# Reciprocals of the value sums by Newton steps on GpSimd in place of VectorE's reciprocal

## The edit

VectorE no longer computes the reciprocals. GpSimd does, in its own stream: a first guess from the bit pattern of the sum (the pattern taken as an integer, times -1, plus a constant), and then four Newton steps of three instructions each, y <- y (2 - s y), every one waiting for the instruction before it. These are thirteen instructions on 128 x 64 elements, eight `tensor_tensor` and five `tensor_scalar`.

```diff
-            def invert(s):
-
-                wait(dve, o_summed, s)
-                nc.vector.reciprocal(inv_sum[:, :], o_sum[:, 1, :]).then_inc(inv_ready, 1)
...
-            def step(i, t, sums=True, between={}):
+            def step(i, t, between={}):
...
-                    if c == CHUNKS - 2 and sums:
-                        invert(u - 2)
                     max_chunk(u, t, c)
...
-            for s in range(UNITS - 2, UNITS + 1):
-                invert(s)
...
+            def invert(s):
+
+                done = (1 + 3 * INV_STEPS) * (s - 1) + 1
+                total = o_sum[:, 1, :]
+                nc.gpsimd.tensor_scalar(inv_sum[:, :].bitcast(I32), total.bitcast(I32), -1.0, INV_MAGIC, ALU.mult, ALU.add).then_inc(inv_ready, 1)
+                for n in range(INV_STEPS):
+                    wait_alone(pool, inv_ready, done + 3 * n, pool_turns)
+                    nc.gpsimd.tensor_tensor(inv_rest[:, :], total, inv_sum[:, :], ALU.mult).then_inc(inv_ready, 1)
+                    wait_alone(pool, inv_ready, done + 3 * n + 1, pool_turns)
+                    nc.gpsimd.tensor_scalar(inv_rest[:, :], inv_rest[:, :], -1.0, 2.0, ALU.mult, ALU.add).then_inc(inv_ready, 1)
+                    wait_alone(pool, inv_ready, done + 3 * n + 2, pool_turns)
+                    nc.gpsimd.tensor_tensor(inv_sum[:, :], inv_rest[:, :], inv_sum[:, :], ALU.mult).then_inc(inv_ready, 1)
+                wait_alone(pool, inv_ready, done + 3 * INV_STEPS, pool_turns)
...
                 wait_alone(pool, o_stored, DMA * (s - 1), pool_turns)
-                wait_alone(pool, inv_ready, s, pool_turns)
+                invert(s)
                 nc.gpsimd.tensor_tensor(o_out[:, :], o_sum[:, 0, :], inv_sum[:, :], ALU.mult).then_inc(o_scaled, 1)
```

More of the change, by code:

```diff
@@ L42 @@
 PBUFS = 16
+INV_MAGIC = float(0x7ef31200)
+INV_STEPS = 4
 STBUFS = 3
@@ L167, in build @@
         inv_sum = sb("inv_sum", [P, QW])
+        inv_rest = sb("inv_rest", [P, QW])
         o_out = sb("o_out", [P, QW])
@@ L902, in place_tokens @@
                 nc.vector.tensor_copy(slots[:, :], top[:, :]).then_inc(slots_ready, 1)
-            step(-1, 0, sums=False)
+            step(-1, 0)
             dve.wait_ge(ranks_ready, 1)
             nc.vector.tensor_copy(ranks[:, :, :, :].rearrange("p a t e -> p (a t e)"), pv[:, :]).then_inc(ranks_copied, 1)
-            step(-1, 1, sums=False)
+            step(-1, 1)
             dve.wait_ge(ranks_copied, 1)
-            step(0, 0, sums=False, between={6: sum_tiles})
+            step(0, 0, between={6: sum_tiles})
             step(0, 1, between={3: count_blocks, 10: place_tokens})
```

## What the kernel has to compute

```python
xn = layernorm(x)                              # x: 1 x 4096 x 256
q, k, v = split((xn @ Wqkv + bqkv).reshape(b, s, 16, 48))
scores = einsum('bqhd,bkhd->bhqk', q, k) / sqrt(16)
attn = softmax(scores, axis=-1)
out = einsum('bhqk,bkhd->bqhd', attn, v).reshape(b, s, e) @ Wout + bout
expert_id = argmax(xn @ wr + br, axis=-1)      # 8 experts
ffn = gelu(xn @ w1[expert] + b1[expert]) @ w2[expert] + b2[expert]
result = x + out + ffn
```

## The kernel as it stood

| what | value |
|---|---|
| median of 3 runs | 3034.3 us (3030.93 to 3034.36) |
| profiled execution | 3032.8 us, span 3031.0 us |
| mean granted TensorE clock | 0.983 |
| PE busy | 2884.2 us (95%) |
| DVE busy | 2541.8 us (84%) |
| ACT busy | 2404.2 us (79%) |
| POOL busy | 582.0 us (19%) |

### One profiled run, no edit

The page is one execution under the profiler, slowest core; times in us unless marked ns, Lnnn a source line. Parts: engine busy times, 40 slices in busy tenths (PEclk is TensorE's granted clock), DMA queues, the critical chain, the costliest instruction groups (busy, mean ns, idle before and its releaser), DMA issues.

```text
span 3031.0 us, 99113 instructions
## 1 busy us (share of the span) xinstructions
PE 2884.2 (95%) x26738; PEld 1159.7 (38%) x26738; DVE 2541.8 (84%) x2663; ACT 2404.2 (79%) x4626; POOL 582.0 (19%) x1530
## 2 busy tenths in 40 slices
PE   6989999999999999999999999999999999889998
PEld 4413333333333333333333333333333333278887
DVE  5699999999999999999999999999999999321111
ACT  5269999999999999999999999999999999712221
POOL 0012222222222222222111111111111111112231
PEclk9879999999999999999999999999999999999999
DMA  5313333333333333333322222222222223355553
GB/s 188 88 36 62 62 62 60 59 62 61 59 63 62 63 63 63 63 63 62 63 62 62 62 62 61 62 61 58 62 62 59 61 62 62 80 210 205 199 218 122
DMA packets 258493, 246.61 MB, mean 81 GB/s; under 512 B 196882, under 2 KB 234008, under 8 KB 240280
## 3 DMA queue, kind: packets, MB, share of 16 engines
q1 hardware_dynamic: 251546, 229.89, 33.5%
q0 software_dynamic: 6912, 16.28, 1.4%
HBM read 186.77 MB, written 27.04 MB: 71 GB/s over the span
## 4 chain that ended last, share of the span: by engine, by line
PE 84%; issue 5%; ACT 4%; DVE 3%; POOL 1%; SPq 1%; DMA 1%; POOLq 0%; ACTq 0%; DVEq 0%
PE pv L552 35%; PE st L518 31%; PE ring L625 5%; PE st L636 5%; PE ring L527 3%; ACT big L715 3%; DVE chunk_max L837 2%; PE ring L487 2%; ACT pv_sb L696 1%; POOL v_unit L966 1%; PE st L460 1%; SPq L363 0%; PE st L614 0%; DVE stats L776 0%; PE ring L470 0%
## 5 line engine op out<-in xcount | busy, mean ns | idle before, releaser
L837 DVE TENSOR_REDUCE chunk_max<-ring 128x1 f32<-128x1024 f32 x2048 | 2355.4, 1215 | 54.4 <-PE ring L527 42.6
L715 ACT ACTIVATE big<-st 128x512 f32<-128x512 f32 x4096 | 2196.9, 595 | 207.1 <-PE st L518 150.8
L552 PE MATMUL pv<-big,v_unit 128*32 128x256 f32 x16384 | 1310.8, 392 | 61.4 <-POOL v_unit L966 33.7
L518 PE MATMUL st<-queries,keys 51*128 51x512 f16 x4096 | 1289.3, 381 | 9.6 <-issue 6.5
L527 PE MATMUL ring<-keys,queries 48*128 48x512 f16 x4096 | 1265.5, 385 | 13.9 <-DVE chunk_max L837 11.8
L518 PEld LDWEIGHTS st<-queries,keys 51*128 51x128 f16 x4096 | 344.0, 93 | 946.9 <-issue 858.1
L552 PEld LDWEIGHTS pv<-big,v_unit 128*32 128x32 f32 x16384 | 326.6, 108 | 679.6 <-issue 666.7
L527 PEld LDWEIGHTS ring<-keys,queries 48*128 48x128 f16 x4096 | 356.0, 93 | 89.3 <-DVE chunk_max L837 42.4
L992 POOL TENSOR_TENSOR o_pairs<-o_in 128x256 f32<-128x256 f32 x128 | 93.3, 729 | 1041.6 <-DMA o_in<-pv_sb 1041.6
L736 ACT ACTIVATE big<-ring,b_sb 128x256 f32<-128x256 f32 x184 | 77.0, 470 | 241.3 <-PE ring L625 241.3
L625 PE MATMUL ring<-big,v_all 128*128 128x256 f32 x736 | 164.4, 382 | 0.8 <-DVE big L926 0.8
(11 more groups left out here) (99 smaller groups left out, 869.6 us busy)
## 6 DMA issues: line engine op xcount, KB each, us to landing
keys<-k_parts SPq DMA_DIRECT2D x256, 256.0 KB
v_all<-w SPq DMA_DIRECT2D x46, 1024.0 KB, 6.8
keys<-k_parts SPq DMA_DIRECT2D x256, 128.0 KB
o_in<-pv_sb SPq DMA_DIRECT2D x1024, 32.0 KB, 2.2
queries<-q_parts SPq DMA_DIRECT2D x256, 32.0 KB
queries<-max_rows SPq DMA_DIRECT2D x384, 1.0 KB
x_sb<-x SPq DMA_DIRECT2D x4, 1024.0 KB, 9.6
token_rows<-wide SPq DMA_DIRECT2D x4, 1024.0 KB, 4.6
```

The costliest lines, as they stand in the source:

```text
L518: nc.tensor.matmul(st[:, (1 + item) % STBUFS, :], keys[LOW:LOW_END, t, j * P:(j + 1) * P], queries[LOW:LOW_END, t, :], start=True, stop=Tr ...
L552: last = nc.tensor.matmul(pv[c:c + VCOL, lo:hi], v_unit[:, t, j, :], probs[:, j % PBUFS, lo:hi], start=(j < 4 and half == 0), stop=(j >= K ...
L715: nc.scalar.activation(probs[:, j % PBUFS, :], st[:, (1 + item) % STBUFS, :], ACT.Exp, scale=0.25).then_inc(st_taken, 1)
L837: nc.vector.tensor_reduce(chunk_max[:, t, c // NKC, c % NKC:c % NKC + 1], ring[:, c % 2, :, :].rearrange("p a b -> p (a b)"), axis=X_AXIS, ...
```

## Timing with the edit

The edit cost 14.3% of the run time.

The changed kernel takes 3466.64 us (median of 4 runs, 3462.97 to 3467.71) beside 3033.05 us for the kernel before. The ratio is 1.1426, with a 95% interval of 1.1408 to 1.1444: slower by 434 us.

A forecast was written before the change was run, and what follows sets the result against it. The loop between SyncE's stores and loads and GpSimd's chain was to bound each unit at 22.5 us; 3.3 us of waiting per unit over about 124 units adds 410 us, giving 3445 us, range 3385 to 3500.

The forecast's parts named there:

- a loop with SyncE's in-order stream: Attention stage, once per unit: SyncE's store, key, query and sums loads, then GpSimd's scaling releasing the next store; 22.5 us.
- its terms: Pieces of one loop turn: 6.7 + 7.2 + 1.4 + 6.4 + 0.3 + 0.6 = 22.6 us, less a tenth, 22.5 us.
- The thirteen instructions: GpSimd between additions and scaling: products 2.6, scalar instructions 1.2, hand-overs 2.6, together 6.4 us.
- late row maxima: Attention stage: late row maxima hold back the scores, so TensorE and VectorE wait 3.3 us per unit.
- some 0.5 us between SyncE's store and its next load: Within SyncE's 7.2 us from store to first sums load, some 0.5 us was a wait for TensorE, leaving 6.7.
- The strongest rival in the forecast: SyncE's slack hides GpSimd's chain; VectorE keeps 0.47 us per unit, 60 us in all, about 2975 us; chance of faster 0.04.

## Afterwards

### Why the prediction was right, and which of its terms missed

The measured time lies in the stated range and 22 us above the stated 3445. The forecast was that the thirteen GpSimd instructions would close a loop with SyncE's in-order stream, and that the loop would set the length of a unit. That is what the runs showed; that its terms came to 22.5 us for a turn that took 22.46 and 22.8 was in part luck, as told below.

**The main cause.** The chain of thirteen dependent GpSimd instructions, 6.5 us where the wait for VectorE and its reciprocal of 0.55 us had taken 3.0, lies between the loads of one unit's sums and the store of its scaled rows. SyncE issues in order: behind that store stand the next unit's key and query loads, and behind these the next sums loads, which GpSimd needs for the next turn. The loop has no slack left and takes 22.46 us in the trace where a unit took 19.18: the gap between the second addition and the scaling has grown by 3.5 us, and so has the unit; between the first and the last unit this is 428 of the 434 us. With the store alone moved behind the key and query loads, and all of GpSimd's work unchanged, the kernel took 3014.25 us instead of 3466.64, and SyncE's waits for GpSimd, 345.4 us in 1000 before the move, were gone from its list. With the same thirteen instructions placed behind the scaling in the kernel before, where no store waits for them, it took 3056.24 us. The cause is thus the place of the chain in SyncE's order, not GpSimd's work.

SyncE issues nothing between 1525.54 and 1533.92 us, although the key and query loads behind the store need nothing of GpSimd's. The Trainium skill, "DMA: Bandwidth & Descriptors", section "Anatomy of one DMA — SWDGE (gpsimd) path", says that DMA engines do not wait on semaphores, and that such a wait happens on the issuing sequencer before dispatch; the trace of SyncE's DMAs agrees.

**The size of the loop.** It was forecast at 22.5 us and measured at 22.46 and 22.8 in two successive turns, and 22.6 to 22.7 as the mean of the units. The thirteen instructions were forecast at 6.4 us and took 6.53: products 319 ns, scalar instructions 243 ns against the estimated 240, hand-overs 0.18 to 0.20 us. The one gap longer than those is 0.36 us, ahead of the first instruction.

**Who waits.** The forecast was that late row maxima would hold back TensorE. In the changed kernel the three DMAs of the row maxima are issued from 1501.08 to 1503.04 us, and TensorE starts its next unit at 1504.44 (timeline of TensorE):

```profile
1504.44 0.37 PE L521 MATMUL st<-queries,keys 51*128 51x512 f16 x1 [3.75 <-DMA queries<-max_rows]
```

The forecast had TensorE and VectorE both wait 3.3 us per unit. VectorE does, by 3.5 us. TensorE is idle only 306.9 us more over the span, 2.4 us per unit, and busy 127.6 us more (3011.8 for 2884.2) with the same number of matmuls, since more of them run at the lower clock (mean granted clock 0.925 for 0.983); the forecast had no such term, and the sum needed none.

**What was mis-sized.** First, the forecast took some 0.5 us between SyncE's store and its next load for a wait on TensorE that the loop would squeeze out. It is not one: that gap was 0.52 and 0.94 us in the trace before and is 0.58 and 0.90 us after, when TensorE is done long before. So it is, mostly at least, SyncE's own time, and from the store to the first sums load the loop takes 6.77 and 7.10 us by turns and not 6.7. On the other side, the sums take 6.86 us from their first load to GpSimd, and not 7.2: the forecast read a turn in which the eight loads took 5.47 us to issue, and in most turns they take 5.15. So the sum of a turn came out nearly right by an error of 0.2 us, on average, and one of 0.3 us the other way, and that is luck. In the middle of the trace the unit was 3.5 us longer and not 3.3. Between the first and the last copy into `v_unit`, one for each unit, its mean was 22.63 us over 19.26 before, 3.37 us more for each of 127 units, so the units cost 427.9 us more, where the forecast counted 3.3 us for each of 124, 410 us. Second, the end was left out: the last two units are scaled one after the other with nothing beside them, from GpSimd's first addition to the store 8.25 us each and not 2.55, and what comes behind the units grew by 10.6 us. Together, 18 and 11 us, less the 4.0 us that came off ahead of the units, are 25 us, 3 us more than the miss of 22, which is within the spread of the runs.

**The freed time of VectorE was over-valued.** The strongest rival in the forecast was that the GpSimd chain would hide and the time freed on VectorE be kept, 0.47 us per unit, 60 us in all, for a time of 2975 us. With the store moved in both, the kernel with Newton steps took 3014.25 us and the kernel with VectorE's reciprocal 3030.52: 16 us. VectorE's busy time fell by some 0.37 us per unit, 0.15 of that came back as idle time, since TensorE's scores were not there sooner, and 11 us went at the end.

**What the clock did.** After the wait of 3.75 us TensorE's matmuls of 512 columns went from 0.38 to 0.60 us, and the granted clock was 0.64 over 1504 to 1508 us (0.50 from 1506 to 1508) and 1.00 again from 1512 us on, so a part of this unit ran at 1.2 GHz. The Trainium skill, "TensorE: Matmul & The Clock Gate", Part 1, tells of just these two levels, 1.2 GHz after idleness and 2.4 GHz after sustained work; the trace agrees. The lower clock set nothing here: no piece of the 22.46 us is TensorE's, and with two Newton steps in place of four the time fell by 353 us, the length of the chain taken out (2.9 us for each of some 124 units, 355 us), and not by more.

### What to carry to other kernels

Before work moves to an idle engine, look for what its result releases, and what stands behind that in the in-order stream of the one who waits: here an engine busy 19% of the time cost 14%, because its 6.5 us sat in front of a store that sat in front of the next loads. Add up the whole loop from the trace and compare it with the length of a unit; a chain of small dependent instructions costs its hand-overs too, here 0.19 us beside 0.24 to 0.32 us of work. If such a loop closes, reorder the waiting stream first: one store moved took back all 434 us and 19 more. On VectorE one reciprocal took 0.55 us, on GpSimd its thirteen instructions 6.5 us; and yet, once the store was moved in both kernels, the one with GpSimd's thirteen was 16 us shorter: in that kernel VectorE is busy 83% of the span and GpSimd 35%. The Trainium skill, "GPSIMD Engine Reference", section 4.1 "Engine selection", advises VectorE for an elementwise addition, product or maximum; no run here gives both engines the same instruction.

### What the runs showed of the hardware that was not expected

With the thirteen instructions added behind the scaling, GpSimd's busy time was 1066.9 us instead of 582.0, and this did not slow VectorE's maxima: they read 1024 columns of PSUM in 1213 ns, and 1215 ns without, and behind 1500 us, where no wait of TensorE for GpSimd is listed, the unit stayed at 19.20 for 19.18 us. And an instruction that frees its engine need not free its full duration: a reciprocal of 0.54 us gave back some 0.37 us of VectorE's busy time, as it overlapped the maxima on either side by 0.08 us each.
